# Hybrid block (convolution mixer, experts, recurrent layer): two banks for the candidate, an earlier normalisation and a shorter statistics chain

## The chip, the cores and the metric

One core of a Trainium2 chip runs the whole program in one launch. The metric is the time of an execution on the device in microseconds (us). Engines: PE is the matrix engine (TensorE; PEld are its weight loads), DVE the vector engine, ACT the scalar engine, POOL the GpSimd engine, SP the one that here only issues DMAs. PSUM is the memory that PE writes, in banks of 2 KB per partition; SBUF is the on-chip memory of 128 partitions.

## The reference

The input has 8 batches of 1024 tokens with 128 features. Four layers follow each other, each one a residual on a layer normalisation without weights:

```python
x = x + mixer(layernorm(x))       # projections, 3-tap convolution, gate,
                                  # long convolution over 1024 tokens, gate, w_out
x = x + ffn(layernorm(x))         # 16 experts
x = x + mingru(layernorm(x))
x = x + ffn(layernorm(x))

def mingru(x):                    # 128 -> 512 -> 128, over 1024 tokens
    x_in   = silu(x @ W1 + b1)
    x_skip = silu(x @ W2 + b2)
    z      = sigmoid(x_in @ Wz + bz)
    h_til  = x_in @ Wh + bh       # the candidate
    h[s]   = (1 - z[s]) * h[s-1] + z[s] * h_til[s]
    return (x_skip + h) @ Wo + bo

def ffn(x):                       # top-1 of 16 experts, at most 512 tokens each
    score = softmax(x @ Wg + bg); gate, idx = max(score), argmax(score)
    pos   = rank of the token within its expert; kept if pos < 512
    y     = relu(x @ W1[idx] + b1[idx]) @ W2[idx] + b2[idx]
    return y * gate, 0 where not kept
```

## The kernel before

The program is a sequence of stages: the mixer (projections, convolution, normalisation of the input), the long convolution as Toeplitz matmuls, `build_mixer_out`, the first experts, `build_recurrent`, the second experts. Each stage is written by hand as one instruction stream per engine; the streams meet in semaphores. All products in float32 are made of three matmuls on rounded parts: high x high, low x high, high x low. So each operand has a high part (made on ACT) and a low part (a subtraction on DVE).

**The statistics chain.** `row_stats` (line 128) runs `bn_stats` on every row of 128 and then `row_stats_end` (141), which joins the two half statistics and calls `rsqrt_steps` (103): a reciprocal root from a shifted integer and three Newton rounds of three instructions each. `Chain.link` is an instruction that the next one waits for by a semaphore; `Chain.step` isn't waited for at once. `row_stats_steps` counts the instructions of the chain. The mixer calls it 8 times on 128x8 values, the recurrent stage once per chunk for its input and once per chunk for the router, on 128x4.

**build_mixer_out** (313) takes 8 batches b. Per batch DVE gates the convolution's output (`gate_y`, 533), PE projects it, DVE adds the input (`rows`, 543) and takes `bn_stats`; `stats` (557) leaves variance and mean. POOL makes the reciprocal root (`deviation`: a power at 388 and a product at 392), ACT normalises, PE transposes and makes the router's logits, DVE does `one_hot` (574) and `slot_rows` (588), which gives the indices. POOL then sends the rows to the experts' slots with one indirect DMA for each tile of 128 rows (399), 8 per batch. The order on DVE is rows(b), stats(b), one_hot(b-1), gate_y(b+1), slot_rows(b-1). The order on POOL is half of the sends of b-2, deviation(b), the other half.

**build_recurrent** (1464) works on 16 chunks c of 512 rows, one step each (`par` is c modulo 2). `chunks` writes steps 0 and 1 out, loops over pairs of steps 2 to 13, and writes 14 and 15 out. A step has four quarters m, each 128 of the 512 hidden features. PE per quarter: 12 matmuls of Z, then [m = 0: `transpose_in(c+1)` and the output projection of c-1], an up projection of c+1 (3 matmuls, `pU`), router work, the 12 matmuls of H into `pH` after a wait on `b_done`, and another up projection. `transpose_out(c-1)` comes after H in quarter 1. DVE per quarter: the low parts, `gate` (1779: (pH + bias) times z, counts `b_done`), `scan` (1787, the recurrence, counts `scan_done`). Between them stand, in quarter 1, the router's one-hot of c-2; in quarter 2 `new_rows(c-1)` (1770), which adds the transposed output to the residual and runs the router's normalisation; in quarter 3 `norm_stats(c+2)` and `norm(c+2)` (1751), which write `XN` for `transpose_in`, then `gate(3)`, a low part, `low_in(c+2)` (1757, the low half `xtl` of the transposed input), `scan(3)` and the router's slots. POOL per quarter: the sum of h and skip (1554), and the router's sends (308). ACT makes `xth` (1676), the gates, silu pieces (1683) and the sum's high half (1690). The eight PSUM banks are pX, pU0, pU1, pZ, pH, pY, pO, pS. `pX` takes the transposed input (and the router's transposes), `pO` the transposed output.

Of the kernel before, what the change touches and what calls it, by code (L numbers as in the profile page):

```python
# [12 lines left out]
I32 = mybir.dt.int32  # L13
ALU = mybir.AluOpType
# [3 lines left out]
P = 128  # L18
B, L, D = 8, 1024, 128
PARTS = ((0, 0), (0, 1), (1, 0))  # L20
NT = B * L // P
# [81 lines left out]
def rsqrt_steps(nc, ch, y, t, v, half_magic=1597463007.0):  # L103

    vi, yi = v.bitcast(I32), y.bitcast(I32)
    ch.link(nc.vector.tensor_scalar(yi, vi, 1, None, ALU.logical_shift_right))
    ch.link(nc.vector.tensor_scalar(yi, yi, -1.0, half_magic, ALU.mult, ALU.add))
    for _ in range(3):
        ch.link(nc.vector.tensor_tensor(t, y, y, ALU.mult))
        ch.link(nc.vector.scalar_tensor_tensor(t, t, -0.5, v, ALU.mult, ALU.mult))  # L110
        ch.link(nc.vector.scalar_tensor_tensor(y, t, 1.5, y, ALU.add, ALU.mult))


RSQRT_STEPS = 11
# [26 lines left out]
def row_stats_end(nc, ch, st, sm):  # L141

    ch.wait()
    mean, rstd, var, tmp = (sm[:, k, :] for k in range(4))
    ch.step(nc.vector.tensor_tensor(mean, st[:, :, 1], st[:, :, 4], ALU.add))
    ch.step(nc.vector.tensor_tensor(tmp, st[:, :, 1], st[:, :, 4], ALU.subtract))
    ch.link(nc.vector.tensor_tensor(var, st[:, :, 2], st[:, :, 5], ALU.add))
    ch.step(nc.vector.tensor_scalar(mean, mean, 0.5, None, ALU.mult))
    ch.step(nc.vector.tensor_tensor(tmp, tmp, tmp, ALU.mult))
    ch.link(nc.vector.tensor_scalar(var, var, 1.0 / D, EPS, ALU.mult, ALU.add))  # L150
    ch.link(nc.vector.scalar_tensor_tensor(var, tmp, 0.25, var, ALU.mult, ALU.add))
    rsqrt_steps(nc, ch, rstd, tmp, var)
    ch.link(nc.vector.scalar_tensor_tensor(var, mean, -1.0, rstd, ALU.mult, ALU.mult))
# [6 lines left out]
def row_stats_steps(n):  # L160
    return n + 8 + RSQRT_STEPS

# [150 lines left out]
def build_mixer_out(nc, ins, scr, keep, loads):  # L313
# [8 lines left out]
    with ExitStack() as ctx:  # L322
# [13 lines left out]
        idx, power = sb("idx", [P, NT], I32), sb("power", [P, 1])  # L336
        pZ, pO, pX, pL, pC = ps("pZ", [P, L]), ps("pO", [P, L]), ps("pX", [P, L]), ps("pL", [P, FREE]), ps("pC", [P, FREE])
        pL, pC = (p[:, 0:N * NE].rearrange("p (j e) -> p j e", e=NE) for p in (pL, pC))
        (w_landed, filled, parts_ready, z_ps, z_ready, o_ps, rows_ready, chain, v_ready, nm_ready, xn_ready, xt_ps, xt_ready,
         lg_ps, small, expin, exped, onehot, count_ps, slots_ready, sent, stored) = (sem(x) for x in (  # L340
             "w_landed filled parts_ready z_ps z_ready o_ps rows_ready chain v_ready nm_ready xn_ready xt_ps xt_ready "
# [25 lines left out]
        def _(pool):  # L367
# [5 lines left out]
            pool.memset(power[:], -0.5).then_inc(filled, 1)  # L373
            pool.wait_ge(filled, 6)
            for k in range(3):
                pool.memset(ones3[32 * k:32 * k + 1, :], 1.0).then_inc(filled, 1)
            pool.wait_ge(filled, 9)
# [5 lines left out]

            def deviation(b):

                pool.wait_ge(v_ready, b + 1)
                rstd = rows_of(b)[:, :, C_RSTD]
                pool.tensor_tensor(rstd, sm[:, 2, :], power[:].broadcast_to([P, N]), ALU.pow).then_inc(nm_ready, 1)
                pool.wait_ge(nm_ready, 2 * b + 1)
                if b:  # L390
                    pool.wait_ge(xn_ready, 2 * b)
                pool.tensor_tensor(sm[:, 3, :], sm[:, 4, :], rstd, ALU.mult).then_inc(nm_ready, 1)
# [11 lines left out]
            for b in range(B):  # L404
                if b >= 2:
                    send(b - 2, range(HF))
                deviation(b)
                if b >= 2:
                    send(b - 2, range(HF, N))
            for b in (B - 2, B - 1):  # L410
                send(b, range(N))
# [3 lines left out]
        def _(act):  # L415
            def norm(b):
                act.wait_ge(nm_ready, 2 * b + 2)
                for h in range(2):
                    for j in range(HF * h, HF * h + HF):
                        last = act.activation(XN[:, j, :], rows_of(b)[:, j, 0:D], ACT.Identity,  # L420
                                              scale=rows_of(b)[:, j, C_RSTD:C_RSTD + 1], bias=sm[:, 3, j:j + 1])
                    last.then_inc(xn_ready, 1)
# [21 lines left out]
        def _(pe):  # L444
# [46 lines left out]
            pe.wait_ge(filled, 10)  # L491
# [15 lines left out]
        def _(dve):  # L507
            def constants3():
# [12 lines left out]
                dve.wait_ge(filled, 6)  # L521
# [34 lines left out]
            def stats(b, c):  # L556

                total, gap, var = sm[:, 0, :], sm[:, 1, :], sm[:, 2, :]
                if b:
                    dve.wait_ge(nm_ready, 2 * b)  # L560
# [5 lines left out]
                nc.vector.tensor_scalar(sm[:, 4, :], total, -0.5, None, ALU.mult)  # L566
                c.link(nc.vector.scalar_tensor_tensor(gap, gap, 0.25, gap, ALU.mult, ALU.mult))
                nc.vector.scalar_tensor_tensor(var, var, 1.0 / D, gap, ALU.mult, ALU.add).then_inc(v_ready, 1)
# [895 lines left out]
def build_recurrent(nc, weights, x, out, slots, keep, loads):  # L1464
# [7 lines left out]
    with ExitStack() as ctx:  # L1472
# [13 lines left out]
        pX, pU, pZ, pH, pY, pO, pS = ps("pX"), [ps("pU0"), ps("pU1")], ps("pZ"), ps("pH"), ps("pY"), ps("pO"), ps("pS")  # L1486
# [89 lines left out]
        def _(pe):  # L1576
# [6 lines left out]
            def transpose_in(c):  # L1583
                pe.wait_ge(xn_ready, c + 1)
                for j in range(CT):
# [37 lines left out]
            def step(c, par):  # L1623
                for m in range(EC):
# [22 lines left out]
                    gate_block(c, par, m, WH, pH, h_ps)  # L1647
# [87 lines left out]
        def _(dve):  # L1735
            nc.vector.tensor_scalar(bz2[:], cols[:, V_BZ:V_BZ + EC], 0.5, None, ALU.mult)
            dve.sem_inc(b_done, 1)
# [37 lines left out]
            def gate(c, m):  # L1775
# [3 lines left out]
                nc.vector.scalar_tensor_tensor(BB[:, m, :], pH[:], cols[:, V_BH + m:V_BH + m + 1], Z[:, m, :],  # L1779
                                               ALU.add, ALU.mult).then_inc(b_done, 1)  # L1780

            def scan(c, par, m):

                dve.wait_ge(b_done, EC * c + m + 2)
# [5 lines left out]
            def step(c, par):  # L1790
                if exists(c - 1):
                    low_sum(c - 1, EC - 1)
                for m in range(EC - 1):
# [7 lines left out]
                    scan(c, par, m)  # L1801
                    if m == 1:
# [53 lines left out]
```

## Time and profile before

| | |
|---|---|
| Median of 3 runs | 1339.02 us (1334.33 to 1339.55) |
| The profiled execution's own time | 1336.81 us |
| Its span in the profile | 1335.0 us |
| PE busy | 995.0 us, 75% |
| DVE busy | 982.5 us, 74% |
| ACT busy | 679.0 us, 51% |
| POOL busy | 494.5 us, 37% |
| Mean granted clock of PE | 0.858 of full |

The stages in the profiled span: mixer 0 to 180, long convolution 180 to 317, mixer_out 317 to 445, experts 445 to 590, recurrent 590 to 1200, experts 1200 to 1335. Busy time is the time in which an engine executes an instruction; waits, branches and the issue of DMAs are not in it. PE's granted clock is given as a share of full speed, 1.00 or about 0.5 at any one moment; a mean lies between. A row's idle time is put down to the instruction that released the engine last, or to "issue" where nothing in the profile released it.

### The profile page before, as it was taken

The numbers are of one execution on the slowest core, as the hardware profiler recorded it, in microseconds if no ns is written. First come the engines' busy times: TensorE is split into PE (matmuls) and PEld (weight loads), VectorE is DVE, ScalarE is ACT, GpSimd is POOL, SyncE is SP. The second block draws the span as 40 slices with busy tenths as digits, with TensorE's granted clock in tenths as the row PEclk, the third lists the DMA queues.
The fourth block names the chain that finished last, engine by engine and source line by source line (L and its number), as shares of the span: only waits on it lengthen the run. The fifth ranks groups of instructions, "written<-read, shape, count | busy, mean of one in ns | idle before, by whom it ended". The sixth has DMA issues, their size and how long they took to land. (4 is left out here: it accounts for less than half of the span.)

```text
span 1335.0 us, 21031 instructions
## 1 busy us (share of the span) xinstructions
PE 995.0 (75%) x6233; PEld 789.2 (59%) x6233; DVE 982.5 (74%) x2691; ACT 679.0 (51%) x1124; POOL 494.5 (37%) x397
## 2 busy tenths in 40 slices
PE   3353535665775499909999999999999999728995
PEld 1132225655764377607877777777777777616773
DVE  5889877554675399745778787877887887647994
ACT  2464651000443499916555555455545455207994
POOL 0354652000577257741112232323122223230777
PEclk9676766677766699959999999999999999958998
DMA  2083944995422433420001111000000000025331
GB/s 70 9 180 81 189 64 90 198 198 135 146 75 64 161 101 107 154 63 9 16 9 33 33 32 31 28 8 28 28 27 27 29 20 19 19 63 185 98 96 47
DMA packets 121452, 99.11 MB, mean 74 GB/s; under 512 B 8417, under 2 KB 108590, under 8 KB 121384
## 3 DMA queue, kind: packets, MB, share of 16 engines
q1 hardware_dynamic: 112252, 85.96, 27.0%
q0 software_dynamic: 8192, 11.90, 2.8%
q10 hardware_dynamic: 940, 0.54, 0.2%
q8 instruction: 19, 0.31, 0.1%
q14 instruction: 49, 0.40, 0.1%
HBM read 69.05 MB, written 34.47 MB: 78 GB/s over the span
## 5 line engine op out<-in xcount | busy, mean ns | idle before, releaser
L1554 POOL TENSOR_TENSOR b_sf<-b_h,b_sk 128x512 f32<-128x512 f32 x64 | 87.8, 1373 | 384.1 <-DVE b_h L1787 384.0
L1580 PE MATMUL b_pH<-b_xih,b_Wh_high 128*128 128x512 f32 x256 | 106.0, 414 | 25.1 <-DVE b_bb L1779 25.1
L1223 POOL DMA_INDIRECT x<-e_o,e_token x64 | 84.0, 1313 | 57.6 <-DVE e_o L1369 35.6
L1580 PE MATMUL b_pH<-b_xih,b_Wh_low 128*128 128x512 f32 x256 | 101.6, 397 | 0.0
L1580 PE MATMUL b_pH<-b_xil,b_Wh_high 128*128 128x512 f32 x256 | 101.2, 395 | 0.0
L1082 PE MATMUL pY<-VG,toep 128*128 128x64 f16 (+4 forms) x1920 | 68.7, 202 | 43.6 <-DVE VG L1067 36.2
L1360 DVE TENSOR_TENSOR e_htl<-e_hf,e_hth 128x512 fp32r<-128x512 f32 x128 | 85.9, 688 | 19.9 <-ACT e_hth L1309 19.8
L1580 PE MATMUL b_pZ<-b_xih,b_Wz_high 128*128 128x512 f32 x256 | 100.0, 390 | 0.0
L1580 PE MATMUL b_pZ<-b_xih,b_Wz_low 128*128 128x512 f32 x256 | 99.7, 390 | 0.0
L1580 PE MATMUL b_pZ<-b_xil,b_Wz_high 128*128 128x512 f32 x256 | 99.6, 389 | 0.0
L1223 POOL DMA_INDIRECT out<-e_o,e_token x64 | 78.3, 1223 | 56.3 <-DVE e_o L1369 37.6
L308 POOL DMA_INDIRECT slots<-b_rows,r_idx x64 | 74.1, 1158 | 66.6 <-DVE r_idx L295 53.2
L1765 DVE TENSOR_TENSOR b_sl<-b_sf,b_sh 128x512 fp32r<-128x512 f32 x64 | 44.0, 687 | 71.1 <-ACT b_sh L1690 56.9
L1308 ACT ACTIVATE e_hf<-e_pH,cols 128x512 f32<-128x512 f32 x128 | 93.1, 728 | 5.5 <-PE e_pH L1238 5.4
L1082 PEld LDWEIGHTS pY<-VG,toep 128*128 128x128 f16 x1920 | 67.1, 109 | 45.2 <-DVE VG L1067 23.6
L1309 ACT ACTIVATE e_hth<-e_pH,cols 128x512 fp32r<-128x512 f32 x128 | 93.6, 731 | 0.0
L1703 ACT ACTIVATE b_z<-b_pZ,b_bz 128x512 f32<-128x512 f32 x64 | 44.0, 688 | 86.2 <-PE b_pZ L1580 86.2
L1690 ACT ACTIVATE b_sh<-b_sf 128x512 fp32r<-128x512 f32 x64 | 40.0, 625 | 78.9 <-POOL b_sf L1554 78.9
L399 POOL DMA_INDIRECT slots<-o_rows,o_idx x64 | 62.9, 982 | 24.9 <-issue 20.0
L1580 PEld LDWEIGHTS b_pH<-b_xih,b_Wh_high 128*128 128x128 f32 x256 | 49.2, 192 | 35.2 <-DVE b_bb L1779 26.4
L797 PE MATMUL pP<-X0T,Y 128*128 128x512 f32 x96 | 55.1, 730 | 11.0 <-ACT X0T L865 5.2
L1094 ACT ACTIVATE Y<-pY 128x512 f32 x16 | 9.6, 598 | 101.5 <-PE pY L1082 101.5
(279 smaller groups left out, 2982.5 us busy)
## 6 DMA issues: line engine op xcount, KB each, us to landing
toep<-filt_rows SPq DMA_DIRECT2D x16, 1408.0 KB, 16.9
slots<-empty SPq DMA_DIRECT2D x2, 4224.0 KB, 38.4
w1f<-in_L_ffn_W SPq DMA_DIRECT2D x32, 256.0 KB, 3.0
w2f<-in_L_ffn_W SPq DMA_DIRECT2D x32, 256.0 KB, 2.9
e_rows<-slots SPq DMA_DIRECT2D x2, 3696.0 KB, 13.6
U<-in_L_attn_a_u SPq DMA_DIRECT2D x8, 512.0 KB, 4.2
o_rows<-in_L_attn_a_u SPq DMA_DIRECT2D x8, 512.0 KB, 4.7
x<-o_rows SPq DMA_DIRECT2D x8, 512.0 KB, 3.2
```

The source lines that it names most:

```text
L308: pool.indirect_dma_start(out=self.slots, out_offset=bass.IndirectOffsetOnAxis(ap=self.idx[:, par, j:j + 1], axis=0), in_=self.R[:, par, j ...
L399: pool.indirect_dma_start(out=slots, out_offset=bass.IndirectOffsetOnAxis(ap=idx[:, N * b + j:N * b + j + 1], axis=0), in_=R[:, N * b + j, ...
L797: last = pe.matmul(pP[g][:, FREE * h:FREE * h + FREE], w_in[:, g * D:g * D + D], XNT[:, FREE * h:FREE * h + FREE], start=True, stop=True)
L1082: last = pe.matmul(pY[r][:, c, B * d:], toep[:, r, c, k, x0 - P * d:x0 - P * d + P], VG[:, r, v, c, 0:B * (TB - d)], start=d == 0 and (k, ...
L1223: pool.indirect_dma_start(out=out, out_offset=bass.IndirectOffsetOnAxis(ap=token[:, par, j:j + 1], axis=0), in_=O[:, par, j, :], in_offset ...
L1308: act.activation(HF[:, k, :], pH[k % 2][:], ACT.Relu, bias=bias)
L1309: act.activation(HT[0][:, par, k, :], pH[k % 2][:], ACT.Relu, bias=bias).then_inc(h_high, 1)
L1360: nc.vector.tensor_tensor(HT[1][:, par, k, :], HF[:, k, :], f32(HT[0][:, par, k, :]), ALU.subtract).then_inc(h_low, 1)
L1554: pool.tensor_tensor(SF[:, m, :], H[:, par, m, :], SK[:, par, m, :], ALU.add).then_inc(s_done, 1)
L1580: last = pe.matmul(dst, w[i], x[j], start=start and n == 0, stop=stop and n == len(PARTS) - 1)
L1703: act.activation(Z[:, m, :], pZ[:], ACT.Tanh, scale=0.5, bias=bz2[:, m:m + 1]).then_inc(z_read, 1)
L1765: nc.vector.tensor_tensor(S[1][:, m, :], SF[:, m, :], f32(S[0][:, m, :]), ALU.subtract).then_inc(sl, 1)
```

## The change

Three things are done. The statistics chain has one link less in the root (the shift becomes a factor of -0.5 on the integer) and one step less ahead of it (the constant goes into the first sum). In `build_mixer_out` the root moves from POOL to DVE, as the same links, and POOL only sends. In `build_recurrent` H alternates between two banks `pH[m % 2]`; the bank comes from `pO`, which is now the same as `pX`, so `transpose_in(c)` waits until the rows of c-3, which lay in it last, have been read; `b_done` starts one higher, so that H of a quarter waits for the gate of two quarters before; and `norm_stats(c+2)` and `norm(c+2)` go from the end of the step to quarter 0, after the scan. The semaphore counts follow (the memory fills of POOL, the steps of the chain); these lines are left out below.

```diff
@@ -103,15 +103,14 @@
...
     vi, yi = v.bitcast(I32), y.bitcast(I32)
-    ch.link(nc.vector.tensor_scalar(yi, vi, 1, None, ALU.logical_shift_right))
-    ch.link(nc.vector.tensor_scalar(yi, yi, -1.0, half_magic, ALU.mult, ALU.add))
+    ch.link(nc.vector.tensor_scalar(yi, vi, -0.5, half_magic, ALU.mult, ALU.add))
     for _ in range(3):
         ch.link(nc.vector.tensor_tensor(t, y, y, ALU.mult))
         ch.link(nc.vector.scalar_tensor_tensor(t, t, -0.5, v, ALU.mult, ALU.mult))
         ch.link(nc.vector.scalar_tensor_tensor(y, t, 1.5, y, ALU.add, ALU.mult))
...
...
@@ -144,11 +143,10 @@
     mean, rstd, var, tmp = (sm[:, k, :] for k in range(4))
...
     ch.step(nc.vector.tensor_tensor(tmp, st[:, :, 1], st[:, :, 4], ALU.subtract))
-    ch.link(nc.vector.tensor_tensor(var, st[:, :, 2], st[:, :, 5], ALU.add))
+    ch.link(nc.vector.scalar_tensor_tensor(var, st[:, :, 2], D * EPS, st[:, :, 5], ALU.add, ALU.add))
     ch.step(nc.vector.tensor_scalar(mean, mean, 0.5, None, ALU.mult))
-    ch.step(nc.vector.tensor_tensor(tmp, tmp, tmp, ALU.mult))
-    ch.link(nc.vector.tensor_scalar(var, var, 1.0 / D, EPS, ALU.mult, ALU.add))
-    ch.link(nc.vector.scalar_tensor_tensor(var, tmp, 0.25, var, ALU.mult, ALU.add))
+    ch.link(nc.vector.scalar_tensor_tensor(tmp, tmp, 0.25, tmp, ALU.mult, ALU.mult))
+    ch.link(nc.vector.scalar_tensor_tensor(var, var, 1.0 / D, tmp, ALU.mult, ALU.add))
...
     ch.link(nc.vector.scalar_tensor_tensor(var, mean, -1.0, rstd, ALU.mult, ALU.mult))
@@ -370,26 +368,15 @@
...
-            pool.memset(power[:], -0.5).then_inc(filled, 1)
...
-
-            def deviation(b):
-
-                pool.wait_ge(v_ready, b + 1)
-                rstd = rows_of(b)[:, :, C_RSTD]
-                pool.tensor_tensor(rstd, sm[:, 2, :], power[:].broadcast_to([P, N]), ALU.pow).then_inc(nm_ready, 1)
-                pool.wait_ge(nm_ready, 2 * b + 1)
-                if b:
-                    pool.wait_ge(xn_ready, 2 * b)
-                pool.tensor_tensor(sm[:, 3, :], sm[:, 4, :], rstd, ALU.mult).then_inc(nm_ready, 1)
...
@@ -402,19 +389,13 @@
                     ).then_inc(sent, 16)
             for b in range(B):
-                if b >= 2:
-                    send(b - 2, range(HF))
-                deviation(b)
-                if b >= 2:
-                    send(b - 2, range(HF, N))
-            for b in (B - 2, B - 1):
                 send(b, range(N))
             pool.wait_ge(sent, 16 * NT)
...
             def norm(b):
-                act.wait_ge(nm_ready, 2 * b + 2)
+                act.wait_ge(nm_ready, b + 1)
                 for h in range(2):
                     for j in range(HF * h, HF * h + HF):
                         last = act.activation(XN[:, j, :], rows_of(b)[:, j, 0:D], ACT.Identity,
@@ -557,15 +538,21 @@
                 total, gap, var = sm[:, 0, :], sm[:, 1, :], sm[:, 2, :]
                 if b:
-                    dve.wait_ge(nm_ready, 2 * b)
+                    dve.wait_ge(xn_ready, 2 * b)
...
                 c.link(nc.vector.scalar_tensor_tensor(var, st[:, :, 2], D * EPS, st[:, :, 5], ALU.add, ALU.add))
                 nc.vector.tensor_scalar(rows_of(b)[:, :, C_MEAN], total, 0.5, None, ALU.mult)
-                nc.vector.tensor_scalar(sm[:, 4, :], total, -0.5, None, ALU.mult)
...
-                nc.vector.scalar_tensor_tensor(var, var, 1.0 / D, gap, ALU.mult, ALU.add).then_inc(v_ready, 1)
+                c.link(nc.vector.scalar_tensor_tensor(var, var, 1.0 / D, gap, ALU.mult, ALU.add))
+                rstd, t2 = rows_of(b)[:, :, C_RSTD], sm[:, 4, :]
+                c.link(nc.vector.tensor_scalar(rstd.bitcast(I32), var.bitcast(I32), -0.5, 1597463007.0, ALU.mult, ALU.add))
+                for _ in range(3):
+                    c.link(nc.vector.tensor_tensor(t2, rstd, rstd, ALU.mult))
+                    c.link(nc.vector.scalar_tensor_tensor(t2, t2, -0.5, var, ALU.mult, ALU.mult))
+                    c.link(nc.vector.scalar_tensor_tensor(rstd, t2, 1.5, rstd, ALU.add, ALU.mult))
+                nc.vector.scalar_tensor_tensor(sm[:, 3, :], total, -0.5, rstd, ALU.mult, ALU.mult).then_inc(nm_ready, 1)
...
@@ -1483,7 +1470,8 @@
         R = sb("rows", [P, 2, CT, ROW])
...
-        pX, pU, pZ, pH, pY, pO, pS = ps("pX"), [ps("pU0"), ps("pU1")], ps("pZ"), ps("pH"), ps("pY"), ps("pO"), ps("pS")
+        pX, pU, pZ, pH, pY, pS = ps("pX"), [ps("pU0"), ps("pU1")], ps("pZ"), [ps("pH0"), ps("pH1")], ps("pY"), ps("pS")
+        pO = pX
...
@@ -1582,6 +1570,8 @@
             def transpose_in(c):
                 pe.wait_ge(xn_ready, c + 1)
+                if exists(c - 3) and not (isinstance(c, int) and c < 3):
+                    pe.wait_ge(rows_ready, c - 2)
...
@@ -1644,7 +1634,7 @@
...
                     pe.wait_ge(b_done, EC * c + m + 1)
-                    gate_block(c, par, m, WH, pH, h_ps)
+                    gate_block(c, par, m, WH, pH[m % 2], h_ps)
                     if m == 1 and exists(c - 1):
                         transpose_out(c - 1)
...
@@ -1734,7 +1724,7 @@
...
-            dve.sem_inc(b_done, 1)
+            dve.sem_inc(b_done, 2)
             dve.sem_inc(scan_done, EC)
...
@@ -1776,12 +1766,12 @@
                 dve.wait_ge(h_ps, EC * c + m + 1)
                 dve.wait_ge(a_ready, EC * c + m + 1)
-                nc.vector.scalar_tensor_tensor(BB[:, m, :], pH[:], cols[:, V_BH + m:V_BH + m + 1], Z[:, m, :],
+                nc.vector.scalar_tensor_tensor(BB[:, m, :], pH[m % 2][:], cols[:, V_BH + m:V_BH + m + 1], Z[:, m, :],
                                                ALU.add, ALU.mult).then_inc(b_done, 1)
             def scan(c, par, m):
-                dve.wait_ge(b_done, EC * c + m + 2)
+                dve.wait_ge(b_done, EC * c + m + 3)
...
                 nc.vector.tensor_tensor_scan(H[:, par, m, :], A[:, m, :], BB[:, m, :], start, ALU.mult, ALU.add
@@ -1799,15 +1789,15 @@
...
                     gate(c, m)
                     scan(c, par, m)
+                    if m == 0 and exists(c + 2):
+                        norm_stats(c + 2, par)
+                        norm(c + 2, par)
                     if m == 1:
...
                         if exists(c - 2):
...
-                if exists(c + 2):
-                    norm_stats(c + 2, par)
-                    norm(c + 2, par)
                 gate(c, EC - 1)
                 low_sum(c, EC - 2)
                 if exists(c + 2):
```

## Rows read from the trace of the kernel before

**Rows 1.** By stage of the whole program: from:to, length, busy us (instructions) of PE, PEld, DVE, ACT, POOL, PE clock, DMA share, GB/s

```profile
317.00:445.00 128.00, 75.71 (x432) 66.75 (x432) 73.88 (x270) 38.27 (x90) 80.19 (x90) 0.68 0.34 103
590.00:1200.00 610.00, 539.08 (x2560) 438.34 (x2560) 458.23 (x1488) 304.72 (x513) 161.97 (x128) 0.96 0.09 27
```

**Rows 2.** Waits, 610 to 1150: waiter <- releaser: us in all, times, longest.

```profile
PE b_pH L1580 <- DVE b_bb L1779: 22.0, 13, 2.5
...
DVE b_sl L1765 <- issue: 14.2, 5, 3.0
...
PE b_pX L1586 <- DVE b_xn L1751: 7.2, 11, 0.8
```

**Rows 3.** Timeline, PE: start, us, engine, line, operation, out<-in, shapes, [idle before <- releaser].

```profile
698.70 0.50 PE L1580 MATMUL b_pH<-b_xih,b_Wh_high 128*128 128x512 f32 x1 [1.26 <-DVE b_bb L1779]
...
850.56 0.39 PE L1580 MATMUL b_pU<-b_xth,b_W_high 128*128 128x512 f32 x1
...
912.41 0.79 PE L1580 MATMUL b_pH<-b_xih,b_Wh_high 128*128 128x512 f32 x1 [2.26 <-DVE b_bb L1779]
...
1126.17 0.50 PE L1580 MATMUL b_pH<-b_xih,b_Wh_high 128*128 128x512 f32 x1 [1.26 <-DVE b_bb L1779]
...
1156.77 0.50 PE L1580 MATMUL b_pH<-b_xih,b_Wh_high 128*128 128x512 f32 x1 [3.07 <-DVE b_bb L1779]
```

**Rows 4.** One step by PE: length, busy us (instructions), clock, DMA share, GB/s.

```profile
844.60:879.45 34.85, 32.97 (x161) 1.00 0.10 29
```

**Rows 5.** Timeline, DVE, of that step and the next.

```profile
849.34 0.69 DVE L1757 TENSOR_TENSOR b_xtl<-b_pX,b_xth 128x512 fp32r<-128x512 f32 x1
...
861.03 0.69 DVE L1765 TENSOR_TENSOR b_sl<-b_sf,b_sh 128x512 fp32r<-128x512 f32 x1 [3.41 <-ACT b_sh L1690]
...
863.01 0.75 DVE L1779 SCALAR_TENSOR_TENSOR b_bb<-b_pH,cols,b_z 128x512 f32<-128x512 f32 x1 [0.69 <-PE b_pH L1580]
...
877.08 0.85 DVE L138 BATCH_NORM_STATS2 b_st<-b_xb 128x6 f32<-128x128 f32 x4
...
882.97 0.74 DVE L1779 SCALAR_TENSOR_TENSOR b_bb<-b_pH,cols,b_z 128x512 f32<-128x512 f32 x1
...
892.44 0.69 DVE L1765 TENSOR_TENSOR b_sl<-b_sf,b_sh 128x512 fp32r<-128x512 f32 x1 [2.98 <-issue]
```

**Rows 6.** Timeline, ACT.

```profile
879.11 1.25 ACT L1683 ACTIVATE b_sk<-b_pU,cols 128x512 f32<-128x512 f32 x2
...
883.80 0.60 ACT L1676 ACTIVATE b_xth<-b_pX 128x512 fp32r<-128x512 f32 x1 [3.44 <-PE b_pX L1586]
```

**Rows 7.** Timeline, DVE, a statistics chain of the mixer.

```profile
122.80 2.34 DVE L151 SCALAR_TENSOR_TENSOR sm<-sm 128x8 f32<-128x8 f32 x1
125.17 0.17 DVE L106 TENSOR_SCALAR sm<-sm 128x8 int32<-128x8 int32 x1
125.37 0.17 DVE L107 TENSOR_SCALAR sm<-sm 128x8 int32<-128x8 int32 x1
```

**Rows 8.** Timelines, DVE and POOL, of mixer_out.

```profile
333.08 0.17 DVE L562 TENSOR_TENSOR o_sm<-o_st 128x8 f32<-128x8 f32 x1
...
413.45 0.17 DVE L562 TENSOR_TENSOR o_sm<-o_st 128x8 f32<-128x8 f32 x1
...
349.10 1.20 POOL L399 DMA_INDIRECT slots<-o_rows,o_idx  x1 [4.59 <-DVE o_idx L596]
...
442.28 0.97 POOL L399 DMA_INDIRECT slots<-o_rows,o_idx  x1 [0.30 <-issue]
443.56 0.97 POOL L399 DMA_INDIRECT slots<-o_rows,o_idx  x1 [0.31 <-issue]
```

**Rows 9.** Waits, 317 to 445.

```profile
DVE o_rows L543 <- PE o_pO L460: 16.9, 15, 2.5
...
DVE o_sm L574 <- PE o_pL L478: 12.0, 7, 7.9
```

**Rows 10.** Groups, 317 to 445: xcount | busy, mean ns | idle before, releaser.

```profile
L388 POOL TENSOR_TENSOR o_rows<-o_sm,o_power 128x8 f32<-128x8 f32 x8 | 13.5, 1682 | 21.2 <-DVE o_sm L568 21.2
```

More of the change, by code:

```diff
@@ L111, in rsqrt_steps @@
         ch.link(nc.vector.scalar_tensor_tensor(y, t, 1.5, y, ALU.add, ALU.mult))
-RSQRT_STEPS = 11
+RSQRT_STEPS = 10
 def power_of_two_scale(nc, ch, top, p, scale):
@@ L160, in row_stats_steps @@
 def row_stats_steps(n):
-    return n + 8 + RSQRT_STEPS
+    return n + 7 + RSQRT_STEPS
 class Router:
@@ L335, in build_mixer_out @@
         keepers, oh, run = sb("keepers", [P, NE, J1], BF16), sb("oh", [P, NE, J1], BF16), sb("run", [P, NE, J1], BF16)
-        idx, power = sb("idx", [P, NT], I32), sb("power", [P, 1])
+        idx = sb("idx", [P, NT], I32)
         pZ, pO, pX, pL, pC = ps("pZ", [P, L]), ps("pO", [P, L]), ps("pX", [P, L]), ps("pL", [P, FREE]), ps("pC", [P, FREE])
         pL, pC = (p[:, 0:N * NE].rearrange("p (j e) -> p j e", e=NE) for p in (pL, pC))
-        (w_landed, filled, parts_ready, z_ps, z_ready, o_ps, rows_ready, chain, v_ready, nm_ready, xn_ready, xt_ps, xt_ready,
+        (w_landed, filled, parts_ready, z_ps, z_ready, o_ps, rows_ready, chain, nm_ready, xn_ready, xt_ps, xt_ready,
          lg_ps, small, expin, exped, onehot, count_ps, slots_ready, sent, stored) = (sem(x) for x in (
-             "w_landed filled parts_ready z_ps z_ready o_ps rows_ready chain v_ready nm_ready xn_ready xt_ps xt_ready "
+             "w_landed filled parts_ready z_ps z_ready o_ps rows_ready chain nm_ready xn_ready xt_ps xt_ready "
              "lg_ps small expin exped onehot count_ps slots_ready sent stored").split())
@@ L372, in _ @@
             pool.memset(keepers[:], 1.0).then_inc(filled, 1)
-            pool.memset(power[:], -0.5).then_inc(filled, 1)
-            pool.wait_ge(filled, 6)
+            pool.wait_ge(filled, 5)
             for k in range(3):
                 pool.memset(ones3[32 * k:32 * k + 1, :], 1.0).then_inc(filled, 1)
-            pool.wait_ge(filled, 9)
+            pool.wait_ge(filled, 8)
             pool.memset(keepers[:, :, 0:1], 0.0).then_inc(filled, 1)
@@ L490, in _ @@
             pe.wait_ge(w_landed, 32)
-            pe.wait_ge(filled, 10)
+            pe.wait_ge(filled, 9)
             pe.wait_ge(parts_ready, 7)
@@ L520, in constants3 @@
                 c.link(nc.vector.tensor_tensor(part[2][:], rest[:], part[1][:], ALU.subtract))
-                dve.wait_ge(filled, 6)
+                dve.wait_ge(filled, 5)
                 for k in range(3):
```

## The prediction

> **What bounds the kernel now.** I read first the busy times by stage, then the waits of the recurrent stage, then the timelines of its engines through one step, and last the two stages around it that the diff also touches.
>
> By stage [rows 1] the recurrent part takes 610 us of 1335, with PE busy for 539 of them at a granted clock of 0.96; the router's dispatch stage (317 to 445) has no engine busy for more than 80 of 128 us. In the recurrent stage PE is nearly the bound, so its waits are the gain on offer [rows 2]: 22.0 us in 13 waits for `pH`, one in each step, and 7.2 us in 11 short waits for `XN`. On DVE, 5 idle stretches of up to 3.0 us (14.2 in all) are put down to issue, not to another engine: they stand where DVE's loop branches back.
>
> The step is 35.62 us: the same matmul of H, quarter 3, starts at 698.70 and twelve steps later at 1126.17 [rows 3], 427.5 us. Without waits PE would need 32.7: between the first Z matmul at 844.60 and the next step's at 879.45 it is busy 32.97 of 34.85 us [rows 4], less some 0.3 for modelled tails that overlap a wait.
>
> Why the wait is in quarter 3: DVE does the router's normalisation (about 6.2 us) in quarter 2 ahead of `gate(2)`, whose read frees the only `pH`; the matmuls of quarter 3 stand behind it. Then come the normalisation of the rows of c+2 (877.08 to 882.97, 5.9 us) and only then `gate(3)` [rows 5].
>
> **The recurrent stage after the change.** With two banks H3 waits for `gate(1)`, done some 10 us earlier: 22.0 us of waits go. `XN(c+2)` is written a quarter of a step after `transpose_in(c+1)` and nearly a step before its own use: 7.2 us go. That is 29 us, were PE the only limit. What is late next has to be looked for on DVE, since nothing was taken from it but 0.3 us in each of two chains (the mixer's price, below).
>
> DVE's work from the low half of `xt` (849.34) to the end of scan(2) (877.08) is 27.74 us, of which 3.41 and 0.69 are idle [rows 5]: 23.6 of work. The normalisation moves into it after scan(0): +5.9, less 0.3 in each chain, and I get 29.0. From there the ring goes on through other engines: POOL's sum, its high half and two silu pieces on ACT, which works in order, then `xth`, then `xtl` on DVE. Read off: scan(2) ends at 877.08, ACT's pair starts at 879.11 and takes 1.25, `xth` takes 0.60 (at 883.80 it still waits for PE, which the missing waits bring forward) [rows 6]; 2.03 + 1.25 + 0.60, less an overlap of 0.2, is 3.7 us. So 29.0 and 3.7 are 32.7 us per step: the same as PE's 32.7. So in the plain steps the ring just fits.
>
> In every second step DVE's branch stands in it: 3.0 us of idle, seen at 892.44 [rows 5]. Before, it lay beside PE's wait for `pH` (DVE had slack until the next gate). After, I count it in full: 5 times 3.0 = 15.0. PE meets it at U0, the matmul at 850.56 [rows 3], which needs `xtl`: a wait of about 2.4 us, with the rest eaten before.
>
> Twelve steps: 12 x 32.7 = 392.4, plus 15.0, plus 1.5 for one restart at the low clock. For that term: after the wait of 2.26 us at 912.41 the first matmul takes 0.79 instead of 0.50 us [rows 3], that is PE ran at the lower of its two levels (1.2 GHz) for a while; I count about 1.5 us lost each time, and two such cases before. The sum is 408.9 against 427.5: **-18.6**. Bounds: -33.6 if the stall overlaps (392.4 and 1.5 left), 0 if the waits only move.
>
> At the edges: step 15 has the longest wait, 3.07 at 1156.77 [rows 3]; it goes with its restart, -3.2. The steps up to 698.70 hold that row's 1.26, a shorter one, and their restarts: -1.9 (0 to -3). One norm chain before the first step and one after the last stand alone: -0.6.
>
> Nothing for these: `pO` in `pX`: `transpose_in(c+1)` gets a wait on `rows_ready`, and behind it on PE are the down and up matmuls, for which everything else waits. The rows are read in quarter 2 of the step before, some 8 us earlier; if that cover is gone, it costs at most the distance left, and the ring above would already be late by more. `transpose_out` overwrites `pX` 13 us after `xtl` has read it. `b_done` starting at 2 costs nothing. SP's load of c+3 waits for the same norm, now earlier, so it is issued earlier; it may meet the row loads and the router's sends, but the DMA share of the stage is 0.09 [rows 1].
>
> **The mixer.** Eight statistics chains on 128x8 tiles stand in a DVE-bound stretch. From 125.17 to 125.37 one link of the root takes 0.20 [rows 7]; the statistics lose an unlinked step besides, worth between nothing and another 0.20, and I take 0.07: 8 x 0.27 = -2.2, taken as **-2.0** (-1 to -3, as some of it lies beside POOL's hold, for instance 2.34 us at 122.80).
>
> **The dispatch stage (mixer_out).** POOL loses `deviation`: the power takes 13.5 us for 8 [rows 10], and is replaced by ten links and a product on DVE. POOL's sends start at 349.10 and end at 444.53 (443.56 + 0.97); 64 of them at 1.28 from start to start (442.28 to 443.56) are 81.9 of these 95.4 us [rows 8], and the rest is `deviation` and waiting. If the sends alone set the end, up to 13.5 us are won. But DVE hands over the indices. Its `stats` starts at 333.08 for batch 0 and at 413.45 for batch 7 [rows 8]; the first period is 8.5, the other six 11.97, of which 0.67 is waiting for `pL` (4.0 in all without the last; the total of 12.0 holds the 7.9 of the last batch [rows 9]). That leaves 11.3 of a serial loop: gate, projection on PE, rows, statistics, one-hot. The new links at 0.20 add 2.3 and the dropped ones give back 0.2: +2.1. Periods of 13.4 put `stats(7)` at 333.1 + 10.6 + 6 x 13.4 = 424.1, then the indices of batch 6 at 431.5 and those of batch 7 at 440.3. Sixteen sends behind 431.5: 431.5 + 0.9 + 16 x 1.28 = 452.9. **+8.4**. Bounds: -13.5 (sends only) and +12 (no part of the `pL` waits is absorbed).
>
> **The sum.** -2.0 + 8.4 - 0.6 - 1.9 - 18.6 - 3.2 = -17.9. The profiled execution took 1336.8 (span 1335.0, 1.8 around it), 2.2 below the median of the runs, 1339.0; 1336.8 - 17.9 = 1318.9, and I say **1319**.
>
> **Rivals.**
> A. *PE stays the bound.* The stall of the branch overlaps, since DVE's work per step, 29.7 us, is less than PE's: the ring has slack of its own somewhere I did not see (an ACT piece in another order). PE then runs at 32.7: 15 us more, **1304**. For it: the ring and PE come out equal, so an error of 1 us in the ring counts. Against it: the branch sits between scan(3) and the gate of quarter 0, with nothing buffered.
> B. *ACT's own branch counts too.* Before, ACT had 3.44 us of idle ahead of `xth` at 883.80 [rows 6], in which its branch fits. The ring runs through ACT as well; if ACT stalls 3.0 us as DVE does, and 0.8 is hidden, then 5 x 2.2 = +11: **1330**. Against it: the two engines may stall side by side.
> The page *Runtime: NRT & Kernel Launch* of the Trainium skill, in its section on instruction fetch mechanics, says that a taken branch to a target outside the fetched window forces a fetch before execution goes on. The five idles that DVE has at its loop end agree; by that rule every engine with a loop pays it, which speaks for B, while a reading in which the fetches run beside each other would leave the forecast as it is.
> C. *The dispatch stage gets faster.* If DVE's waits for the projection, 16.9 us in 15 [rows 9], absorb the links, the sends set the end: -8 to -22 against the forecast, **1297 to 1311**. Against it: these waits are serial behind DVE's own gate, and move with it.
> D. *Slower: POOL holds the moved chain.* The normalisation of c+2 stood beside one sum of POOL's; now it stands in quarter 0, beside another and beside the router's sends. In the mixer one instruction of the like chain is held for 2.34 us at 122.80 [rows 7]. If every step's chain is held so nearly twice, 4.1 us, a step is 36.8: 12 x 4.1 = +49 over the forecast, **1368**. It decides from 1.5 us per step (17.9 / 12). Against it: POOL is busy for 162 of 610 us in this stage [rows 1], with sums and sends and not with the memory fills of the mixer; before, the chain of 877.08 to 882.97 ran beside a sum and took 5.9.
> The page *GPSIMD Engine Reference*, in its specifications, says that POOL's paths to SBUF are shared with VectorE and meet DVE instructions with two SBUF inputs; the mixer's 2.34 us agree, but that the recurrent chain pays no more than a few tenths is what the rows show so far.
> E. *The change only moves the waits.* PE waits as long for `xtl` as before for `pH`: no gain in the stage, 1336.8 - 2.0 + 8.4 - 0.6 = **1343**.
>
> **Chances.** Forecast 0.52 (own range 1312 to 1325), A 0.18, B 0.14, C 0.07, D 0.05, E 0.04. Range for 8 in 10: 1304 to 1331, which takes in A at its edge and B, and leaves out most of C, D and E. A measurement of this kernel tells about 0.5% (7 us) from no change. Faster: forecast, A, C and most of B, 0.86. Same: the rest of B and E, 0.08. Slower: D and a dispatch stage at its upper bound with E, 0.06.
>
> **What would show it.** Recurrent: no wait of PE for `pH` in quarter 3; plain steps of 32.7 and loop-end steps of about 35.7; PE waiting about 2.4 us at U0 on `xtl` after loop ends. If all steps are alike at 32.7, A; if loop-end steps are 38, B; if the instructions of the chain in quarter 0 take over 1 us, D. Dispatch: last send near 453; below 445 is C. Mixer: the stretch to 180 shorter by 2. The forecast is wrong above all if the ring is longer than the 32.7 that I pieced together, since then every step pays.

## The result and the profile after

The changed kernel takes 1303.49 us (median of 4 runs, 1300.2 to 1307.18) against 1337.47 for the kernel before (4 runs): a ratio of 0.9749, 95% interval 0.9714 to 0.9783. Forecast were 1319, with a range of 1304 to 1331. The direction was right; the gain is 34 us instead of 18, and the time lies just below the range. Its profiled execution took 1307.18, span 1305.4; it was the slowest of its four, so the spans below differ by 29.6 us and not by 34.

By stage, the profiled spans differ like this (first row of each stage's work to the next):

| stretch | before | after | difference |
|---|---|---|---|
| start to the first gate of mixer_out | 324.90 | 322.29 | -2.6 |
| to the first normalisation of the first experts | 124.04 | 134.07 | +10.0 |
| to the first input transposes of the recurrent stage | 147.01 | 149.82 | +2.8 |
| to the first normalisation of the second experts | 607.28 | 567.05 | -40.2 |
| to the end | 131.77 | 132.17 | +0.4 |

Busy time by stretch of the changed kernel, with the columns of [rows 1]; the last row holds its recurrent steps without the ends:

```profile
317.00:452.00 135.00, 78.37 (x424) 69.86 (x424) 87.41 (x346) 37.91 (x89) 62.92 (x65) 0.61 0.32 96
600.00:1169.00 569.00, 530.79 (x2560) 435.69 (x2560) 453.99 (x1424) 302.92 (x513) 158.01 (x128) 0.96 0.10 28
622.00:1134.00 512.00, 509.10 (x2470) 419.40 (x2470) 423.19 (x1291) 289.99 (x493) 144.97 (x115) 1.00 0.09 25
```

PE is busy for 509.1 of 512 us: in the steps nothing holds it any more. The same twelve steps that took 427.5 us take 393.0. The waits of the recurrent stage, to be held against [rows 2]:

```profile
DVE b_sl L1755 <- ACT b_sh L1680: 32.8, 20, 3.6
...
DVE b_sl L1755 <- issue: 1.5, 5, 0.3
...
PE b_pU L1568 <- issue: 0.5, 3, 0.2
```

PE has no wait for `pH` or `XN` in the steps, as forecast. But DVE's "issue" is 1.5 us where it was 14.2 in [rows 2]. The timeline of DVE around the end of a loop pass, to be held against 892.44 in [rows 5]:

```profile
877.22 0.69 DVE L1755 TENSOR_TENSOR b_sl<-b_sf,b_sh 128x512 fp32r<-128x512 f32 x1 [1.43 <-ACT b_sh L1680]
878.86 0.69 DVE L1747 TENSOR_TENSOR b_xtl<-b_pX,b_xth 128x512 fp32r<-128x512 f32 x1 [0.95 <-ACT b_xth L1666]
...
883.66 0.22 DVE L293 TENSOR_REDUCE r_idx<-r_lg 128x4 int32<-128x64 f32 x1
884.17 0.69 DVE L1755 TENSOR_TENSOR b_sl<-b_sf,b_sh 128x512 fp32r<-128x512 f32 x1 [0.29 <-issue]
```

The branch is there, and the idle at it is 0.29 us instead of 2.98. No line of the diff touches the branch. One more row of the page has changed with it, the DMA queue of kind "instruction" (packets, MB, share of the DMA engines), here before:

```profile
q14 instruction: 49, 0.40, 0.1%
```

and after:

```profile
q14 instruction: 23, 0.19, 0.1%
```

Half of that queue's traffic is gone, 0.21 MB, though the program is 40 instructions longer on DVE. The trace also shows when its packets move. In the loop's stretch from 736 to 1096 us (view of the DMA queues with a window) the kernel before has

```profile
q14 instruction: 25, 0.20, 0.2%
```

and the changed kernel has no row of q14 there at all. And in the idle of the kernel before that ends at 892.44 (window 889.4 to 892.5) there is

```profile
q14 instruction: 1, 0.01, 1.1%
```

which starts at 890.3, 0.9 us after the idle began. Each of the five idles holds one such packet.

That gave the theory to test: DVE's stall at the loop end isn't the price of a branch, but depends on where the loop's code lies, and the change moved it by accident. In the program as built, DVE's recurrent loop starts at its instruction 1129 before and at 1185 after: mixer_out grew by 80, the shorter chains took 24 away.

In mixer_out the root's links stand on DVE. The start of `stats` for batches 0 and 7 and the last send, to be held against [rows 8] (timelines of DVE and POOL):

```profile
329.91 0.17 DVE L543 TENSOR_TENSOR o_sm<-o_st 128x8 f32<-128x8 f32 x1
...
423.28 0.17 DVE L543 TENSOR_TENSOR o_sm<-o_st 128x8 f32<-128x8 f32 x1
...
450.78 0.98 POOL L386 DMA_INDIRECT slots<-o_rows,o_idx  x1 [0.30 <-issue]
```

`stats(7)` is at 423.3 (forecast 424.1) and the last send ends at 451.8 (forecast 452.9, before 444.5). The forecast's times leave out that the mixer ends 2.6 us earlier; counted from the first gate, `stats(7)` comes after 101.0 us (forecast 99.2) and the last send ends after 129.5 (forecast 128.0).

### The profile page after: what moved, and what is told of

Read it like the earlier page. It is cut to its first block and busy times, and to the rows that moved or that the text cites. A ratio compares the mean times of both kernels' runs of the same rounds, so it can differ in the third digit from the quotient of the medians.

```text
span 1305.4 us, 20997 instructions
## 1 busy us (share of the span) xinstructions
PE 992.7 (76%) x6233; PEld 790.7 (61%) x6233; DVE 990.7 (76%) x2691; ACT 677.5 (52%) x1124; POOL 471.3 (36%) x380
## 3 DMA queue, kind: packets, MB, share of 16 engines
q0 software_dynamic: 8192, 11.90, 2.9%
## 5 line engine op out<-in xcount | busy, mean ns | idle before, releaser
L1210 POOL DMA_INDIRECT out<-e_o,e_token x64 | 74.0, 1157 | 61.2 <-DVE e_o L1356 46.1
L306 POOL DMA_INDIRECT slots<-b_rows,r_idx x64 | 70.0, 1094 | 63.5 <-DVE r_idx L293 50.0
L1755 DVE TENSOR_TENSOR b_sl<-b_sf,b_sh 128x512 fp32r<-128x512 f32 x64 | 44.0, 687 | 34.2 <-ACT b_sh L1680 32.8
L1225 PE MATMUL e_pH<-e_xth,e_w1h 128*128 128x512 f32 x128 | 57.1, 446 | 5.4 <-DVE e_xtl L1339 2.8
```

The costliest lines, as they stand in the source:

```text
L306: pool.indirect_dma_start(out=self.slots, out_offset=bass.IndirectOffsetOnAxis(ap=self.idx[:, par, j:j + 1], axis=0), in_=self.R[:, par, j ...
L1210: pool.indirect_dma_start(out=out, out_offset=bass.IndirectOffsetOnAxis(ap=token[:, par, j:j + 1], axis=0), in_=O[:, par, j, :], in_offset ...
L1225: last = pe.matmul(dst, w[i], x[j], start=start and n == 0, stop=stop and n == len(PARTS) - 1)
```

## The experiments

All kernels of this section, in one table. "Start" is the instruction of DVE's program at which its recurrent loop begins; "stall" the idle time put down to issue at its five loop ends, each; "step" the mean of twelve steps (from the fourth to the sixteenth group of input transposes on PE); "stage" the time from the first input transposes to the first normalisation of the second experts.

| kernel | start | stall | step | stage | median us |
|---|---|---|---|---|---|
| before | 1129 | 2.8 to 3.0 | 35.62 | 607.3 | 1337.5 |
| before, loop moved | 1185 | 0.3 | 34.87 | 596.7 | 1323.7 |
| chain alone, loop moved | 1185 | 0.3 | 34.27 | 586.9 | 1316.5 |
| banks alone (root on DVE) | 1185 | 0.3 | 34.30 | 585.5 | 1323.3 |
| move alone (root on DVE) | 1185 | 0.3 | 36.57 | 617.3 | 1353.6 |
| recurrent part alone | 1129 | 2.8 to 3.0 | 34.45 | 588.9 | 1319.0 |
| recurrent part alone, loop moved | 1185 | 0.3 | 33.37 | 575.8 | 1304.7 |
| root on POOL | 1105 | 3.4 to 3.7 | 34.35 | 586.7 | 1314.0 |
| root on POOL, loop moved | 1185 | 0.3 | 32.74 | 566.9 | 1294.7 |
| changed | 1185 | 0.3 | 32.75 | 567.1 | 1303.5 |
| changed, loop moved by 200 | 1385 | 2.8 | 33.95 | 581.8 | 1317.5 |
| changed, loop moved by 119 | 1304 | 0.3 to 0.4 | 32.74 | 566.9 | 1301.3 |

**The kernel before with its loop moved.** The only edit puts 56 fills of a scratch tile that nobody reads into DVE's stream, where DVE is idle:

```diff
+        filler = sb("filler", [P, 56], BF16)
...
             one_hot(B - 1, c)
             slot_rows(B - 1, c)
+            for k in range(56):
+                nc.vector.memset(filler[:, k:k + 1], 0.0)
```

> The kernel before with 56 small fills of a scratch tile on DVE, put after the last slot index of mixer_out, where DVE is idle for 17.9 us; they shift the code of DVE's recurrent loop by 56 instructions, as far as the change does. Theory P (place): the stall of 2.8 to 3.0 us at the end of DVE's loop depends on where the loop's code lies in the instruction stream. Then the five stalls shrink to about 0.3 us, and the steps with them from about 36.4 to 35.1: some 5 to 6 us faster than before (0.5%). Theory T (timing): the stall depends on how DVE's work stands to the other engines. Then they stay at 2.9 us and the time is the same within 0.2%.

Measured: 1323.67 us, ratio 0.9909 (0.9894 to 0.9925) to the kernel before. Its DVE at a loop end, and its waits in the recurrent steps:

```profile
882.85 0.22 DVE L295 TENSOR_REDUCE r_idx<-r_lg 128x4 int32<-128x64 f32 x1
883.36 0.69 DVE L1768 TENSOR_TENSOR b_sl<-b_sf,b_sh 128x512 fp32r<-128x512 f32 x1 [0.29 <-issue]
```

```profile
PE b_pH L1583 <- DVE b_bb L1782: 17.0, 13, 1.5
PE b_pX L1589 <- DVE b_xn L1754: 7.2, 13, 0.6
DVE b_sl L1768 <- issue: 1.5, 5, 0.3
```

Fifty-six instructions that compute nothing make the kernel 13 us faster. Place decides, not timing. The gain is more than the 5 to 6 us expected: the stage is 10.5 us shorter, of which the five pairs of steps between loop ends have 8.9 (69.7 each instead of 71.5); the waits for `pH` are 17.0 instead of 22.0, and the 14 matmuls at the lower clock after the two longest waits (912.41 in [rows 3] is one of them) don't occur. The rest, some 3 us, lies in the first experts, whose length varies by as much between kernels with the same code there (147.5 with the root on POOL and the loop moved, 144.6 with the chain alone and the loop moved). The fills cost nothing that shows: the stretch they stand in, from the first gate to the first experts, took 123.6 us with them and 124.0 without.

**The changed kernel with its loop moved.** The same edit with 200 fills.

> The changed kernel with 200 small fills of a scratch tile on DVE at the same place (up to 14 us of work in 16.9 us of idle), which shift the recurrent loop's code by 200 instructions. Theory P: stalls of about 2.9 us come back at the five loop ends. What they cost then tests the ring of the prediction: if DVE's ring is 32.7 us, as predicted, 12 to 15 us (1318 us); if the ring has slack of more than 2 us, 0 to 4 us (1304 to 1308). Theory T: no stalls, time within 2 us of the changed kernel's.

Measured: 1317.54 us, ratio 0.9863 (0.9846 to 0.988). DVE at a loop end and the waits:

```profile
884.98 0.22 DVE L293 TENSOR_REDUCE r_idx<-r_lg 128x4 int32<-128x64 f32 x1
887.96 0.69 DVE L1758 TENSOR_TENSOR b_sl<-b_sf,b_sh 128x512 fp32r<-128x512 f32 x1 [2.77 <-issue]
```

```profile
DVE b_sl L1758 <- issue: 13.9, 5, 2.8
...
PE b_pU L1571 <- DVE b_xtl L1750: 5.8, 10, 0.8
PE b_pY L1571 <- DVE b_sl L1758: 5.1, 7, 1.0
```

```profile
q14 instruction: 50, 0.41, 0.1%
```

The stall is back with the instruction traffic, again with one packet of q14 in each of the five idles, and costs 14.0 us, as the ring of the prediction has it (12 to 15). The ring is the circle of dependent work from one `xtl` on DVE over POOL and ACT to the next. The two sides of the placement are now both shown: it is worth 13 us in the kernel before and 14 in the changed one. The time is that of the forecast, 1319, within 1.5. PE waits for `xtl` at U0, as forecast, but the 2.4 us are spread over two matmul groups and two steps (33.7 and 34.8 instead of 32.7 and 35.7; the pair is 68.5 against 68.4).

**The recurrent part alone.** The last six hunks of the diff on the kernel before.

> The kernel before with the recurrent part of the change alone (two banks for the candidate, shared bank of the transposes, normalisation in quarter 0), with the long statistics chains and the old mixer_out; DVE's loop lies where it lay before. Theory P: stalls stay near 2.9 us; theory T: they go to 0.3. The time between the first and the last input transpose group and the output of the stage: predicted 24 us less than before if the stalls are in the ring (1313 in all), 38 to 43 less if the ring has slack (about 1297 to 1300).

Measured: 1318.95 us, ratio 0.9871 (0.9855 to 0.9888). The loop's start is unmoved, and so is the stall (2.75 to 3.02). The stage is 18.4 us shorter and not 24, and the time 6 us above the 1313 expected. With the stall and the short chains (the experiment above) the stage is 25.5 shorter, so the longer chains have the difference. That the time equals the forecast for the whole change is chance.

**The root on POOL.** The changed kernel without the hunks of mixer_out.

> The changed kernel with mixer_out as before (the reciprocal root on POOL), all else changed. If the move of the root to DVE costs what the profiles suggest (last send 444.5 against 451.8), it is 7 us faster than the changed kernel, about 1296. If the later sends are made up for behind them, it is the same, 1303.

Measured: 1313.99 us, ratio 0.9835 (0.9821 to 0.9849): slower than the changed kernel, a miss for both expectations. They had left out what the first experiment shows: without mixer_out's 80 instructions the loop starts at 1105. Its DVE at a loop end, and its waits:

```profile
881.30 0.69 DVE L1766 TENSOR_TENSOR b_sl<-b_sf,b_sh 128x512 fp32r<-128x512 f32 x1 [3.41 <-issue]
```

```profile
DVE b_sl L1766 <- issue: 17.4, 5, 3.7
PE b_pY L1579 <- DVE b_sl L1766: 9.1, 10, 1.3
PE b_pU L1579 <- DVE b_xtl L1758: 5.7, 9, 0.8
```

The idle that ends at 881.30 (window 877.89 to 881.3) holds two packets of the instruction queue, as do the other four:

```profile
q14 instruction: 2, 0.02, 2.2%
```

An experiment that removes a part moves everything behind it. So the next ones hold the loop at 1185.

**The root on POOL, loop moved.** The kernel above with 80 fills.

> The changed kernel with mixer_out as before, and 80 small fills on DVE in its idle time after the last slot index, so that DVE's recurrent loop lies at instruction 1185 as in the changed kernel (without them, at 1105, it showed stalls of 3.4 us and 1314.0 us). Theory place: no stalls, steps of 32.8 us, 14 to 15 us faster than 1314, so 1297 to 1300, below the changed kernel by the 4 to 7 us that the root on POOL is worth. Rival: the root on POOL is what makes DVE stall there (its own timing): stalls stay at 3.4 and the time at 1314.

Measured: 1294.67 us (1292.95 to 1297.7), ratio 0.9682 (0.9659 to 0.9705). It is the fastest kernel of this study, 8.8 us below the changed one and 19.3 below the same kernel without the fills (14 to 15 were expected). Its mixer_out and recurrent stage (columns of [rows 1]), and its last send:

```profile
317.00:444.00 127.00, 72.83 (x424) 63.82 (x424) 75.39 (x346) 38.41 (x90) 78.58 (x83) 0.68 0.34 103
588.00:1156.00 568.00, 530.98 (x2560) 435.26 (x2560) 453.81 (x1424) 302.95 (x513) 157.50 (x128) 0.96 0.10 28
```

```profile
441.01 0.97 POOL L398 DMA_INDIRECT slots<-o_rows,o_idx  x1 [0.30 <-issue]
```

The last send ends at 441.98 instead of 451.76, the recurrent stage is the same: the root's move to DVE costs 8.8 us by the medians (8.4 forecast; 6.6 if the changed kernel at its third place below, 1301.3, is taken), and has nothing to do with the gain.

**The two halves of the recurrent change.** First the banks, with the normalisation put back:

```diff
-                    if m == 0 and exists(c + 2):
-                        norm_stats(c + 2, par)
-                        norm(c + 2, par)
...
+                if exists(c + 2):
+                    norm_stats(c + 2, par)
+                    norm(c + 2, par)
                 gate(c, EC - 1)
```

> The changed kernel with the normalisation of c+2 back at the end of the step, ahead of gate(3); two banks stay, DVE's loop lies where it lies in the changed kernel. If the two halves of the recurrent change add up, the wait for the candidate's bank (1.35 us a step) goes and the wait for XN (0.6) stays: steps of 33.4, 1311. If DVE's order hands the wait on, PE only meets the normalised rows later: the wait for XN grows to 1.5 to 2.5 us, steps of 34.2 to 34.8, 1319 to 1325.

Then the move, with one bank:

```diff
-        pX, pU, pZ, pH, pY, pS = ps("pX"), [ps("pU0"), ps("pU1")], ps("pZ"), [ps("pH0"), ps("pH1")], ps("pY"), ps("pS")
+        pX, pU, pZ, pH, pY, pS = ps("pX"), [ps("pU0"), ps("pU1")], ps("pZ"), ps("pH"), ps("pY"), ps("pS")
...
-            dve.sem_inc(b_done, 2)
+            dve.sem_inc(b_done, 1)
```

> The changed kernel with one bank for the candidate and the normalisation in quarter 0. If the halves add up, the wait for XN goes and that for the bank (1.35) stays: steps of 34.1, 1319. If the two are coupled, the normalisation in quarter 0 delays gate(0) to gate(2) and the bank's waits grow past 2 us a step: steps of 35 or more, 1330.

And neither, the kernel before with the short chains and its loop at 1185 (80 fills):

> The kernel before with the shorter statistics chain alone, and 80 small fills on DVE as above, so that the recurrent loop lies at 1185 and doesn't stall; it is compared with the kernel before moved in the same way (1323.7). The shorter chain is worth 2 to 2.6 us in the mixer, and in the recurrent stage up to 0.27 us a step (the router's chain stands ahead of gate(2), and so in the wait for the bank): together 1317 to 1321. If it is only worth its mixer part, 1321.5.

Measured: banks 1323.34, ratio 0.9896 (0.987 to 0.9921); move 1353.64, ratio 1.0117 (1.0091 to 1.0143); chain 1316.47, ratio 0.9842 (0.9818 to 0.9867). What PE waits for in the steps of the three, banks alone:

```profile
PE b_pX L1576 <- DVE b_xn L1741: 18.1, 12, 1.6
```

move alone:

```profile
PE b_pH L1568 <- DVE b_bb L1769: 36.0, 15, 3.1
```

chain alone:

```profile
PE b_pH L1581 <- DVE b_bb L1780: 13.1, 13, 1.0
PE b_pX L1587 <- DVE b_xn L1752: 3.4, 12, 0.3
```

Against steps of 34.27 with neither, the banks alone give 34.30, the move alone 36.57, and both 32.74 (the root on POOL, loop moved). The halves don't add up. With the banks alone PE has no wait for `pH` and waits about as long for `XN` (18.1 us in place of 13.1 + 3.4). With the move alone the wait for `XN` is gone, but that for the only bank grows from 13.1 to 36.0: the normalisation now stands ahead of the gates that free it. That is 2.3 us a step worse, and 1353.6 us where 1330 or more was expected. Together they take 1.5 us off each step. The chain alone is worth 7.2 us by the medians and 11.5 by the profiled spans (1321.5 to 1310.0; the profiled run was the fastest of its four), of which the stage has 9.8. The steps are 0.60 us shorter, where up to 0.27 was expected: as much as both chains of a step (0.27 each by the prediction) would give, and not one alone.

**The recurrent part alone, loop moved.** With 56 fills.

> The kernel before with the recurrent part alone and 56 small fills on DVE, so that its loop starts at instruction 1185 and doesn't stall; without them it was 1319.0. If PE is then the bound, as in the kernel with the root on POOL and the loop moved (1294.7), the longer chains cost only their part in the mixer and at the stage's ends, 3 us: 1297 to 1299. If the ring through DVE is still the longer one (two chains of 0.27 us more per step), steps are 33.2 instead of 32.7 and the time is 1303 to 1306.

Measured: 1304.71 us, ratio 0.9762 (0.9738 to 0.9786). PE's waits in the steps:

```profile
PE b_pU L1584 <- DVE b_xtl L1763: 6.5, 10, 0.8
```

Steps of 33.37: with the long chains the ring through DVE is the longer one, and PE meets it at U0. With the short ones steps are 32.74 and that wait is gone. The two chains were worth 0.60 a step above, which puts the ring with short chains at about 33.37 - 0.60 = 32.8, an estimate. Steps of 32.74 say that it isn't longer than that. So the 32.7 of the prediction fits, and so does that ring and PE come out nearly equal.

**A third place.** The changed kernel with 119 fills.

> The changed kernel with 119 small fills instead of 200: the loop starts at instruction 1304. So far the stall stood at starts of 1105 (3.4 us), 1129 and 1385 (2.8; these two are 256 apart) and not at 1185. If the stall repeats with a period of 256 instructions, as code fetched in blocks of that size would do, and needs a loop of 309 that touches three blocks, only a fifth of the starts have it, and 1304 doesn't: about 1303. If the earlier start is what helps, and all later ones stall, it shows 2.8 us five times and 1317.

Measured: 1301.26 us (2 runs), ratio 0.9731 (0.9705 to 0.9756). Its DVE at a loop end:

```profile
878.00 0.69 DVE L1758 TENSOR_TENSOR b_sl<-b_sf,b_sh 128x512 fp32r<-128x512 f32 x1 [0.32 <-issue]
```

No stall at 1304. So the stall stands at 1105, 1129 and 1385 and not at 1185 and 1304, whether there are fills or not; 1129 and 1385 are 256 apart and have the same 2.8 us. Blocks of 256 instructions would give this.

The Trainium skill says so too, in *Runtime: NRT & Kernel Launch*, instruction fetch mechanics: code comes in blocks of 256 instructions, and a branch back stalls if its target isn't among the two blocks held. A loop of 307 to 321 instructions touches two blocks or three, by where it starts. All five places agree with one offset of the program, and the idles with a packet of the instruction queue in each agree with the stall.

The size of the block isn't settled. The packets of q14 have 8,192 bytes, and in one pass of the kernel before (889.4 to 961.4 us) there are five: one in the idle, one at 892.9 just behind it, and three more at 903.5, 926.2 and 954.6. By the count of DVE's instructions in the trace these three start about 128 instructions apart (near 1161, 1290 and 1418). Blocks of 128, with room for the three that the loop touches and the next one but not for more, fit all five places as well. A start at 1257 would tell: on any offset that fits, it stalls with blocks of 128 and not with blocks of 256. It was not run.

## Why the prediction was wrong

**The step that failed** is "five times 3.0 = 15.0", the term for DVE's branch. I took an idle that the trace showed five times as a fixed cost of the loop and carried it over. It measured 5 times 0.3 = 1.5 in the changed kernel, because the code in front of the loop had grown by 56 instructions. With the stall put back the same kernel takes 1317.5, 1.5 us from the forecast; part of that closeness is luck, as in its trace mixer_out is 2.6 us dearer than forecast and the first experts, at nothing in the forecast, are 2.1 shorter. A small term went the same way: the 1.5 us for a restart at the low clock, as no matmul of the twelve steps ran at the lower level. So of 392.4 + 15.0 + 1.5 the first was left, measured 393.0, which is 34.5 below before and just past the bound of 33.6. The time is the one of rival A, but not for its reason. A had the stall overlapped by slack in the ring; there is none (14.0 us lost when the stall is back). The 29.7 us of DVE's work per step that A starts from stands in no row: DVE is busy for 28.8 us in the step of [rows 4].

Linked with it, a second thing was taken too lightly: that the stall in the kernel before "lay beside PE's wait". Removing it there gave 10.5 us in the stage. So it was in the path of both kernels, and of the 34 us of gain 13 to 14 are the placement, by whether the loop is moved in the kernel before or in the changed one. That is no part of what the change is meant to do.

Point by point:

- Mixer, -2.0: the stretch to the first gate is 2.6 shorter, and over all twelve traces 2.1 (324.1 with the long chain, 322.0 with the short). Right.
- mixer_out, +8.4: the experiment gives 8.8 by the medians, the stretch of the traces 10.0. Right, if a little low, by the mechanism forecast: a serial loop on DVE, with 11.6 us in place of 10.6 between the first two `stats` and 13.6 in place of 13.4 between the others.
- The recurrent stage with the stall kept: -24.3 forecast (18.6 + 1.9 + 3.2 + 0.6), -25.5 measured (607.3 to 581.8). Right.
- The waits named: `pH` and `XN` gone, PE waiting at U0 for `xtl` when the ring is longer. Right, spread over two steps.
- Rival B, ACT's own branch: no stall of it shows. ACT's branch at 876.8 us of the changed kernel stands between two rows without idle:

```profile
876.56 0.63 ACT L1680 ACTIVATE b_sh<-b_sf 128x512 fp32r<-128x512 f32 x1 [4.61 <-POOL b_sf L1542]
877.09 1.25 ACT L1673 ACTIVATE b_sk<-b_pU,cols 128x512 f32<-128x512 f32 x2
```

  The prediction took the rule on branches in *Runtime: NRT & Kernel Launch* of the Trainium skill to charge every engine with a loop. As said above, it charges only a target that isn't held. So the question for each engine was where its loop lies and how long it is, and the prediction didn't ask it for DVE either.
- Rivals C and E: the last send is later than before and the steps are shorter, so neither came.
- Rival D, POOL holding the moved chain: the normalisation takes 5.4 to 5.5 us in one kind of step and 6.3 in the other, after 5.8 and 6.0 before, and not 4 us more. That DVE's early normalisation can make the kernel slower is true all the same, but only with one bank (1353.6).
- Sharing `pX` for both transposes: no wait of PE shows up for it in the steps. Right.

By the medians, on one ladder in which each rung changes one thing: loop moved 13.3, shorter chain 7.2, banks and move together 21.8, root on DVE -8.8. That they add up to the 33.5 between the first and the last of these kernels is so by construction; the 34.0 of the result has another session's median of the kernel before (1337.5 for 1337.0).

**What stays open.** That the stall depends on where the loop's code lies is shown by moving it. That DVE waits for code in these idles is read from the packets: one or two of the instruction queue in each of the twenty idles of the four kernels that have them (starts 1129, 1385 and 1105), and over five loop ends of the changed kernel none; no row names the packet as DVE's releaser. The size of the blocks is open. The longer stall at 1105, 3.4 us, goes with two packets in each idle in place of one; that the second makes it longer isn't shown. Nor is it shown why the first experts took 2.8 us more in the profiled execution after; with the loop moved by 200 the same stretch took 144.9, less than the 147.0 before. The ladder's 7.2 for the chain is as uncertain as its medians: with the two banks and the move in place the chain is worth 10.0 (1304.7 to 1294.7).

## What to carry to other kernels

Before a change is credited with a gain, look at the rows whose releaser is "issue" at loop ends, and at the instruction queue's packets within the loop's stretch and within such an idle, in both kernels: if they differ, shift the loop with a few idle instructions and time both kernels in both positions. A stall at a loop end can cost as much as the edit brings, and a part taken out ahead of the loop moves it. Two edits that each take away one wait of the same engine should be tried together as well as apart: here one alone gives nothing in the steps, the other alone is 2.3 us a step worse, and both give 1.5 a step.

## What was unexpected in the hardware

A loop of about 310 instructions on DVE shows 2.8 to 3.7 us of idle at each branch back at some starts (1105, 1129, 1385) and 0.3 at others (1185, 1304), with 48 to 50 against 23 to 25 packets in the instruction queue, and with one or two of them inside each idle. PE's loop, at 699 instructions more than twice as long, shows no idle of its matmuls above 0.2 us put down to issue in the changed kernel. The fastest kernel, 1294.7 us, is 43 us below the one before, and would be 19.3 slower without 80 fills that nobody reads.
